# A graph network of four layers on one core: products of zeros on TensorE in three edge stages and the relation stage, and gathers held back for 24 product groups

### Which function is being tuned?

```python
edge_index = jnp.stack([src, dst])
x = _layernorm(x + _L0_gnn_ref(x, edge_index, edge_attr_16, ...), axis=-1)   # attention with leaky_relu, 4 heads
x = _layernorm(x + _L1_gnn_ref(x, edge_attr_64, edge_attr_9, ..., edge_index), axis=-1)  # tensor product, 8 heads
x = _layernorm(x + _L2_gnn_ref(x, ..., src, dst), axis=-1)                   # exp(clip(k[src] * q[dst])), 4 heads
x = _layernorm(x + _L3_gnn_ref(x, src, dst, edge_type_64, edge_weight1, ...), axis=-1)

# the core of layer 3
W = jnp.einsum('rb,bio->rio', comp, basis)          # one 64 x 64 matrix for each of 64 relations
msg = node_feats[src] * norm
seg = etype.astype(jnp.int32) * N + dst
s = jax.ops.segment_sum(msg, seg, num_segments=R * N).reshape(R, N, -1)
h = jax.nn.relu(jnp.einsum('rni,rio->no', s, W) + bias)
res = jax.nn.relu(node_feats @ res_w.T + res_b)
```

### What does the change do?

A tile ZB of zeros (128 x 512, bf16) is added in four stages, and TensorE multiplies it by itself: 8 products before each chunk's hidden layer in the first edge stage, 6 before each of three of the four quarters of a batch in the third, 5 after each of the first 15 masks of a batch in the last, and one in each of the 200 groups of the relation stage. The zeros are added to a sum, or are overwritten by what follows. In the relation stage GpSimd begins its gathers only after 24 groups are done.

```diff
@@ project_relations (relation stage)
+                ZB = sb("ZB", [P, 512], BF16, ctx)
                     @block.gpsimd
                     def _(pool):
+                        nc.gpsimd.memset(ZB[:, :], 0.0).then_inc(blanked, 1)
                         pool.wait_ge(x_stored, 16)
+                        pool.wait_ge(m_done, 24)
                         for j, (t, c) in enumerate(MADE_COLS):
...
+                        pe.wait_ge(blanked, 1)
                         for u in range(K * 8):
...
                             for n, w in enumerate((whi, wlo)):
+                                if n == 1:
+                                    nc.tensor.matmul(PO[u % 6][:, :], ZB[:, 0:P], ZB[:, :], start=False, stop=False)
                                 last = nc.tensor.matmul(PO[u % 6][:, :], XT2[:, k * P:(k + 1) * P],
                                                         w[:, g * 512:(g + 1) * 512], start=(n == 0), stop=(n == 1))
@@ edges_0 (first edge stage)
                         def hide(t, n, b, first):
                             d, m = e.place(t, n, b)
-                            wait(pe, eat_in[d], (m + 1) * 16)
                             if not first:
                                 wait(pe, rectified, t)
+                                for a in range(8):
+                                    nc.tensor.matmul(HID[:, 512 * (a % 2):512 * (a % 2) + 512], ZB[:, 0:P], ZB[:, :],
+                                                     start=True, stop=True)
+                            wait(pe, eat_in[d], (m + 1) * 16)
@@ edges_2 (third edge stage)
                         def pick(i, q):
+                            if q > 0:
+                                for a in range(6):
+                                    nc.tensor.matmul(PICK[:, 512 * (a % 2):512 * (a % 2) + 512], ZB[:, 0:P], ZB[:, :],
+                                                     start=False, stop=False)
                             wait(pe, compared, 4 * i + q + 1)
@@ edges_3 (last edge stage)
                     def _(pool):
                         nc.gpsimd.iota(CODE_OF[:, :], [[2, MASKS]], base=0, channel_multiplier=0).then_inc(numbered, 1)
+                        nc.gpsimd.memset(ZB[:, :], 0.0).then_inc(blanked, 1)
                         wait(pool, rel_in, 16)
...
                             ins.then_inc(used, 1)
+                            if c < MASKS - 1:
+                                for a in range(5):
+                                    nc.tensor.matmul(MADE[:, 512 * (a % 2):512 * (a % 2) + 512], ZB[:, 0:P], ZB[:, :],
+                                                     start=False, stop=False)
```

More of the change, by code:

```diff
@@ L685, in project_relations @@
                 res_done, res_copied = s("res_done"), s("res_copied")
-                x_stored = s("x_stored")
+                x_stored, blanked = s("x_stored"), s("blanked")
+                ZB = sb("ZB", [P, 512], BF16, ctx)
                 rel_v = rel_tab.rearrange("(p k r) f -> k p (r f)", k=K, r=RELS)
@@ L1171, in edges_0 @@
                 ZQ = sb("ZQ", [P, C, 128], F32, ctx)
+                ZB, blanked = sb("ZB", [P, 512], BF16, ctx), e.sem("blanked")
                 zq_ready, spread_q_zeroed = e.sem("zq_ready"), e.sem("spread_q_zeroed")
@@ L1284, in step @@
                                 wait(pe, b2_in, 16 * 4)
+                                wait(pe, blanked, 1)
                             weigh(t, b, 0, first)
@@ L1341, in _ @@
                         nc.vector.memset(ZQ[:, :, :], 0.0).then_inc(zq_ready, 1)
+                        nc.vector.memset(ZB[:, :], 0.0).then_inc(blanked, 1)
                         wait(v, e.ready, e.N_READY)
```

### What does the profiler show before the change?

The page is one execution under the profiler, slowest core; times in us unless marked ns, Lnnn a source line. Parts: engine busy times, 40 slices in busy tenths (PEclk is TensorE's granted clock), DMA queues, the critical chain, the costliest instruction groups (busy, mean ns, idle before and its releaser), DMA issues. The chain is left out here.

```text
span 4994.0 us, 55453 instructions
## 1 busy us (share of the span) xinstructions
PE 3791.1 (76%) x16273; PEld 2684.0 (54%) x16273; DVE 4031.5 (81%) x5761; ACT 2083.0 (42%) x3734; POOL 3677.1 (74%) x3384
## 2 busy tenths in 40 slices
PE   2677777762999999999999946788883656677651
PEld 1344444442888888888888834334441433333321
DVE  4788888874799999999999956999997647677663
ACT  0577777761344444444444423555554322222221
POOL 6777777764788888888888727777776567777774
PEclk6899999985999999999999967899996778888875
DMA  8788778763788888888888734444443662222221
GB/s 305 257 281 281 282 280 279 273 223 131 288 315 327 315 324 317 323 319 319 322 317 324 283 74 128 136 136 138 135 127 101 265 228 70 66 69 72 66 62 44
DMA packets 359630, 1074.10 MB, mean 215 GB/s; under 512 B 100998, under 2 KB 124354, under 8 KB 315012
## 3 DMA queue, kind: packets, MB, share of 16 engines
q1 hardware_dynamic: 241524, 852.49, 45.6%
q0 software_dynamic: 102208, 156.10, 12.7%
q10 hardware_dynamic: 15696, 63.31, 3.1%
HBM read 678.05 MB, written 392.57 MB: 214 GB/s over the span
## 5 line engine op out<-in xcount | busy, mean ns | idle before, releaser
L1874 PE MATMUL COLS<-CF,XF 128*128 128x256 f32 x6272 | 1486.3, 380 | 5.8 <-DVE XF L1982 5.8
L1874 PEld LDWEIGHTS COLS<-CF,XF 128*128 128x128 f32 x6272 | 1135.4, 190 | 130.1 <-DVE XF L1982 6.2
L1137 ACT ACTIVATE OUT<-SC 128x576 f32<-128x576 f32 (+3 forms) x392 | 576.9, 1472 | 1110.2 <-DVE SC L1072 752.6
L1841 POOL DMA_INDIRECT G<-x_tab,SRC x784 | 835.1, 1065 | 229.7 <-issue 209.5
L1020 POOL DMA_INDIRECT G<-xl_tab,SRC x752 | 729.3, 970 | 229.2 <-issue 223.4
L1020 POOL DMA_INDIRECT G<-rel_tab,REL x672 | 642.8, 957 | 205.0 <-issue 204.7
L1020 POOL DMA_INDIRECT G<-kv_tab,SRC x608 | 602.2, 991 | 190.5 <-issue 176.4
L1451 PE MATMUL PICK<-HOT,X 125*128 125x512 bf16 x2200 | 527.7, 404 | 145.6 <-ACT TURNED L1489 130.2
L1623 PE MATMUL MADE<-XM,W 128*128 128x512 f32 x896 | 486.4, 701 | 159.9 <-DVE XM L1711 159.8
L1451 PEld LDWEIGHTS PICK<-HOT,X 125*128 125x128 bf16 x2200 | 224.3, 103 | 434.6 <-issue 205.4
L1264 PE MATMUL WK<-W,HT 128*128 128x256 f32 x1568 | 443.1, 409 | 0.0
(11 more groups left out here) (310 smaller groups left out, 6918.1 us busy)
## 6 DMA issues: line engine op xcount, KB each, us to landing
SHB<-ea9t SPq DMA_DIRECT2D x196, 1024.0 KB
wkv_tab<-WKV SPq DMA_DIRECT2D x98, 1024.0 KB, 6.2
WKV<-wkv_tab SPq DMA_DIRECT2D x98, 1024.0 KB, 6.1
scan<-OUT SPq DMA_DIRECT2D x196, 288.0 KB, 5.0
scan<-OUT ACTq DMA_DIRECT2D x98, 576.0 KB
rel_tab<-YS SPq DMA_DIRECT2D x50, 1024.0 KB, 12.6
RAW<-spread SPq DMA_DIRECT2D x196, 256.0 KB
spread_q<-ZQ SPq DMA_DIRECT2D x98, 512.0 KB
```

The source lines that it names most:

```text
L1137: nc.scalar.activation(self.OUT[d][:, :, 0:WD], SC[b][:, 0:WD, 1:1 + C].rearrange("p r j -> p j r"), ACT.Copy).then_inc(self.copied_out, 1)
L1841: pool.indirect_dma_start(out=e.G[0][b][:, col, :], out_offset=None, in_=x1_tab, in_offset=bass.IndirectOffsetOnAxis(ap=SRC[:, at:at + 1], ...
L1874: nc.tensor.matmul(acc, XF[b][:, k, edges_], CF[:, k, :], start=(k == 0), stop=False)
```

### What were the times without the change?

| | |
|---|---|
| median of 3 runs | 4996.97 us (4993.9 to 4999.69) |
| profiled execution, its own time | 4996.15 us |
| its span in the profile | 4994.0 us |
| mean granted clock of TensorE | 0.879 |
| busy in the span: TensorE / VectorE / ScalarE / GpSimd | 3791.1 / 4031.5 / 2083.0 / 3677.1 us |

### What did the forecast say?

The prediction took GpSimd's gathers to pace the first and last edge stages, VectorE the third, and stores the relation stage. Losses of 11 (relation) + 5 (last) + 1 (first and third) us gave 5014 us, range 4999 to 5045 us.

### Faster or slower?

Change in run time: +0.44%.

The changed kernel takes 5018.87 us (5015.14 to 5020.23, 8 runs); the kernel before took 4996.57 us in the 8 runs beside it. The ratio is 1.0044, with a 95% interval of 1.0033 to 1.0055: 22 us slower. The prediction was 5014 us, in a range of 4999 to 5045 us.

The account below looks back on a forecast made before the run.

Parts of the forecast that it names:

- the slack: Relation stage: of 10.4 us between the gathers' end and the next stage, some 5 us were for the stores, 5 for the barrier.
- the delay of the gathers: Relation stage: waiting for 72 products (16.6 us, plus 2 to 3 for a slow clock) starts the gathers about 16 us later.
- The term: Relation stage: with its gathers held, the stage ends about 11 us later.
- The last edge stage: 75 products a batch add 17 us to TensorE's 35, in about 54 us a batch; 5 us counted as lost.
- The first half of the mechanism: Last edge stage: VectorE's 62.4 us wait grows 3 to 5 us in each of 13 batches; its gather wait absorbs most.
- The spill: Last edge stage: TensorE and VectorE, waiting for each other, get close to 54 us a batch; 5 us spills onto the gathers.
- The faster clock: Edge stages: a TensorE clock above 0.84 to 0.95 buys nothing, as GpSimd or VectorE sets the pace; stores hold the relation stage.
- The first and third edge stages: 8 products a chunk (1.8 us) and 18 a batch (4 us) go into TensorE's waits; 0 to 3 us lost, 1 in the sum.

### Why was the prediction right?

**The main cause is the hold on the gathers of the relation stage.** The change made GpSimd wait for 24 product groups there, and lengthened each group by a product of zeros. With that wait alone taken out and all zeros kept, the kernel took 5000.7 us in place of 5018.9; with the wait alone and no zeros it took 5010.4 us, against 4996.6 before. The changed kernel's relation stage is 17.5 us longer, of the 22 us in all. The wait without zeros made it 11.8 us longer, and the zeros made the wait 6.0 us longer.

**How it works.** GpSimd issues 112 gathers in that stage, one after the other, 139 us in every kernel measured, then comes its instruction DRAIN, and the kernel's barrier is passed when the drains of all engines have ended. The table has, for each of six kernels, the start of the first gather behind the store that opens the stage, the stage's length to the first instruction of the next, how long before that instruction the last gather and the last store were issued, the time from the last gather's end to the end of GpSimd's drain, and how long before that the last of the other engines had drained (us):

| kernel | first gather | stage | last gather to next stage | last store to next stage | last gather's end to end of GpSimd's drain | others drained earlier by |
|---|---|---|---|---|---|---|
| before | 6.0 | 156.1 | 11.3 | 19.6 | 9.3 | 4.6 |
| zeros in the first edge stage only | 4.4 | 156.1 | 12.5 | 19.5 | 10.8 | 4.1 |
| zeros in the last edge stage only | 4.5 | 155.5 | 12.4 | 18.8 | 10.4 | 4.1 |
| all zeros, no hold | 4.4 | 155.1 | 12.0 | 8.9 | 10.3 | 0.6 |
| hold only | 17.8 | 167.9 | 11.2 | 32.8 | 9.2 | 17.9 |
| changed kernel | 23.8 | 173.6 | 10.9 | 26.1 | 9.2 | 17.9 |

The column of the last gather is nearly constant, 10.9 to 12.5 us, and that of the last store runs from 8.9 to 32.8 us. GpSimd's drain is the last one in every row, and the next stage began 0.8 to 1.0 us after it. So the gathers and the drain behind them set the stage's end, before the change too. The first four rows leave them a slack of a microsecond or so, since starts of 4.4 to 6.0 us gave the same stage within 1.0 us. The stores have a small part in that slack: in these four kernels, where they still ran beside the last gathers, the gathers' last packets ended 4.1 to 5.8 us after the last gather and the drain took 9.3 to 10.8 us, in the other two 1.2 us and 9.2 us. GpSimd had no room for a delay of 18.

**The step that was mis-sized: the slack.** The prediction had the delay of the gathers nearly right, about 16 us; counted from the store of x it was 17.8 us. (Its working, 72 products at 0.23 us plus 2 to 3 us of slow clock, makes 19 us; that gives 16 only because the first product starts 2.8 us ahead of the first gather in the kernel before, which it does not say.) It then read the 10.4 us between GpSimd's last gather and the next stage as 5 us of waiting for the stores and 5 us of barrier, one after the other, and let only 11 us of the delay through. The stores were indeed done 4.7 us after the last gather's end, but GpSimd's own drain ran beside them and took 9.3 us, and the barrier took the last microsecond. With the stores long done the gap was as long (10.0 us in the changed kernel), and the kernel with the hold alone passed on 11.8 us of 11.8. The term was 17.5 us, not 11. The Trainium skill, Perfetto Trace Analysis, DMA Instruction — SWDGE (GPSIMD), says that the end which the profiler shows of such a DMA is the end of the making of its descriptors, not of the movement of data. The trace agrees: in the changed kernel the last packets of the gathers ended at 4072.7 us, 1.2 us after the last gather's end at 4071.4, and in the kernel before, with the stores under way beside them, 4.1 us after it. The DMA engines were idle from 4073 us on, and GpSimd's drain still lasted until 4080.6. Why it takes that long no run here shows. The trace of the kernel before already had such drains at other stages' ends: GpSimd's ended 8.9 us after the last gather's end in the first edge stage and 8.5 us after it in the last one, but 2.8 us in the third.

**The last edge stage.** The prediction counted 5 us: TensorE and VectorE wait longer for each other, VectorE takes it from its time of waiting for gathers, and what is left spills over onto the gathers. The profiled runs have 5.1 us between the changed kernel and the one before, and 3.7 us between the means of three kernels with these zeros and three without; the whole time, 4999.9 us with these zeros alone against 4996.6, does not separate this from nothing. The first half of the mechanism held. VectorE's wait for the last product of a batch grew from 62.4 to 108.6 us, 3.6 us for each of 13 batches where 3 to 5 had been forecast, and a wait of 64.2 us for TensorE came in before its masks, while its wait for gathers fell from 147.7 to 26.0 us (4116 to 4866 us, as far behind the stage's start as the stretch of before). The spill was another than forecast, and that the 5 us came out is luck. GpSimd was not held up: its idle time before the 672 gathers is 204.6 us after 205.0. The gathers themselves took 4.6 us longer in total. With the zeros nearly all batches come at 54.6 us, the time of 43 gathers, and in each of the last eight a gather that starts 0.31 us into VectorE's operation on CODE takes 1.73 us in place of the usual 0.94; before, the batches came 49 to 61 us apart and fewer gathers were caught so.

**The faster clock.** That it would buy nothing on the path was the reason to forecast no gain, and in sum that held: the granted clock rose from 0.95 to 1.00 in the first edge stage and from 0.879 to 0.913 in the mean, and with the hold taken out all zeros together left the kernel at 5000.7 us (ratio 1.0007, interval 0.9998 to 1.0016). No run has the faster clock without the added products, so what it gives alone is not shown. The waits of the first edge stage show what clock and products of zeros do there together. The kernel before, 140 to 1090 us:

```profile
PE WK L1261 <- ACT WKV L1314: 220.1, 129, 2.5
...
DVE T L1368 <- DMA G<-xl_tab,SRC: 79.7, 41, 5.4
```

and the changed kernel:

```profile
PE WK L1271 <- ACT WKV L1325: 118.1, 98, 2.4
ACT HT L1317 <- PE HID L1260: 115.5, 89, 3.0
...
DVE PROJ L1368 <- PE PROJ L1284: 40.3, 67, 2.0
DVE T L1380 <- DMA G<-xl_tab,SRC: 39.3, 38, 5.4
```

TensorE's wait for ScalarE shrank by 102 us, and new waits for TensorE took its place: 115.5 us on ScalarE and 40.3 us on VectorE. VectorE's wait for gathers fell by 40.4 us, about as much as its wait for TensorE rose (34.8 us, from 5.5). Waits moved from one engine to another, while GpSimd's idle time before the 752 gathers stayed at 229.2 us.

**The first and third edge stages.** The prediction counted 0 to 3 us lost there, 1 in its sum. The first gained about 4 us by the traces (the gathers took 963 ns in the mean in the kernel with only these zeros and 970 ns before), which the whole time does not show (4995.5 us against 4996.6). In the third, from its first gather to the relation stage's store of x, there are 873.1 and 872.0 us in the kernels with its zeros and 870.0 to 872.8 us in those without: no difference that can be told from scatter. By the spans the kernel lost 21.0 us where the terms of the prediction add up to 17: 6.5 us too little in the relation stage, and 2.6 us too much ahead of it (1 us of loss counted, 1.6 us of gain measured).

### What carries over to other kernels?

Before an engine is made to wait, ask whether its own row of work, added up, already reaches to the end of the stage; here 112 gathers at 1.25 us filled 139 of 156 us, and of the 11 us from the last one's start to the next stage all but some 2 were GpSimd's own drain, which moves with the gathers. An engine's idle time before a barrier is not slack by itself: look up in the trace which engine's drain ended last, and how long the same engine's drain takes at other stages' ends. And products of zeros that raise TensorE's clock are worth trying where TensorE's real products end the waits. Where GpSimd's gathers, VectorE or the stores did, they brought nothing: here they raised it from 0.95 to 1.00 in the first edge stage, from 0.88 to 0.93 in the third and from 0.84 to 0.93 in the last, and the kernel did not get faster.

### What was not expected of the hardware?

- GpSimd's drain behind the row of gathers ended 9.2 to 10.8 us after the last gather's end in six kernels, although the DMA engines were idle for the last 7.6 us of it in the changed one. At the end of the third edge stage, also behind gathers, it ended after 2.8 us.
- The 52 MB of stores of the relation stage and 200 more products fit into the same stage, but not without a trace. With zeros in every group and no hold the last store was issued 146.2 us behind the store of x (3903.7 to 4049.9), where it had been 136.5 us, and only GpSimd's row of gathers hid it. The stores no longer set the pace there: in the changed kernel ScalarE and VectorE waited for TensorE's products before they copied them (77.9 and 67.8 us), where before they had mostly waited for the stores to free a buffer (61.1 and 49.5 us). The stretch of the changed kernel from 3980 to 4020 us (PE, PEld, DVE, ACT, POOL busy, clock, DMA share, GB/s)

```profile
3980.00:4020.00 40.00, 40.00 (x174) 23.09 (x176) 21.08 (x34) 18.11 (x33) 30.25 (x33) 1.00 0.99 397
```

has TensorE busy without a pause and 397 GB/s, where it was 30.11 of 40 us and 406 GB/s.
- The granted clock fell before TensorE stopped: in the changed kernel it was 1.00 until 4058 us, 0.82 from 4058 to 4060 and 0.50 (1.2 GHz) from 4060 on, while TensorE ran 50 products of 64 columns from 4054.5 to 4061.1 us without a gap in the profile.
- Gathers on GpSimd took 963 ns in the mean in the first edge stage with zeros on TensorE and 970 ns without, because fewer of them were long; the cause is open.
- In the last edge stage a gather that starts 0.31 to 0.65 us after the start of one operation of VectorE (1.23 us, on CODE) ends 2.04 to 2.05 us after that start in all six kernels, so its duration, 1.39 to 1.73 us there in place of 0.94, depends on when it meets it.
